# Routing inside the output projection, Wo prepared in attention's last batch, first loads on SyncE

**Profiler page.** One profiled execution on the slowest core, in us unless ns is written; L12 is line 12 of the kernel. 1 busy time (PEld: TensorE's weight loads), 2 busy tenths in 40 slices (PEclk: granted clock), 3 DMA queues, 4 the chain that ended last, 5 costly groups with the idle time before them and its releaser, 6 DMA issues. The chain is left out here.

```text
span 1859.6 us, 29535 instructions
## 1 busy us (share of the span) xinstructions
PE 1637.0 (88%) x11205; PEld 1464.5 (79%) x11206; DVE 1013.3 (54%) x2261; ACT 786.7 (42%) x1797; POOL 654.6 (35%) x690
## 2 busy tenths in 40 slices
PE   4799999999999999999999996896089999999980
PEld 1799998998999999999989995675067788888760
DVE  4667677677777677677687664755111111111115
ACT  2365665655556556556556554323011111111110
POOL 3122223223232332233232322121756625625506
PEclk8799999999999999999999998897589999999995
DMA  6740010010010010100100001871543323223019
GB/s 228 237 143 9 9 41 9 9 44 9 7 44 9 12 38 9 34 19 9 41 9 9 9 9 43 271 194 56 154 172 146 126 108 141 107 73 141 34 56 300
DMA packets 78213, 144.90 MB, mean 78 GB/s; under 512 B 8496, under 2 KB 46016, under 8 KB 78064
## 3 DMA queue, kind: packets, MB, share of 16 engines
q1 hardware_dynamic: 65566, 98.27, 16.9%
q0 software_dynamic: 10944, 43.05, 6.7%
q10 hardware_dynamic: 1586, 2.01, 0.4%
HBM read 93.50 MB, written 46.14 MB: 75 GB/s over the span
## 5 line engine op out<-in xcount | busy, mean ns | idle before, releaser
L1585 PE MATMUL ps_h<-w,x_slotsT 128*128 128x512 f32 x1152 | 275.3, 398 | 11.9 <-POOL w L1486 10.2
L558 POOL TENSOR_TENSOR prob<-ipa_exp,rsum 112x8 f32<-112x8 f32 x128 | 25.9, 202 | 721.8 <-DVE rsum L719 721.8
L694 DVE TENSOR_TENSOR pT_l<-ps_ring,pT_h 125x448 fp32r<-125x448 f32 x384 | 237.7, 620 | 68.6 <-ACT pT_h L611 67.9
L1585 PEld LDWEIGHTS ps_h<-w,x_slotsT 128*128 128x128 f32 x1152 | 217.8, 191 | 57.7 <-issue 10.9
L800 PE MATMUL ps_ring<-ident,prob 112*125 112x112 f32 x1536 | 228.6, 272 | 4.5 <-POOL prob L562 4.5
L562 POOL TENSOR_SCALAR prob<-prob,rsum 112x746 f32<-112x746 f32 x256 | 227.5, 902 | 0.0
L623 ACT ACTIVATE prob<-ps_s,nmax 112x746 f32<-112x746 f32 x256 | 226.0, 885 | 0.0
L800 PEld LDWEIGHTS ps_ring<-ident,prob 112*125 112x125 f32 x1536 | 208.1, 190 | 7.3 <-issue 6.5
L611 ACT CAST pT_h<-ps_ring 125x448 fp32r<-125x448 f32 x384 | 206.7, 539 | 13.5 <-PE ps_ring L800 4.9
L809 PE MATMUL ps_ring<-pT_h,V 125*128 125x224 f32 x768 | 181.4, 282 | 24.3 <-DVE pT_l L694 23.1
L809 PEld LDWEIGHTS ps_ring<-pT_h,V 125*128 125x128 f32 x768 | 148.9, 194 | 40.7 <-DVE pT_l L694 38.9
(11 more groups left out here) (206 smaller groups left out, 3306.4 us busy)
## 6 DMA issues: line engine op xcount, KB each, us to landing
stage<-in_L_ffn_c_fc POOLq DMA_DIRECT2D x6, 3072.0 KB, 11.5
slots_scratch<-zero SPq DMA_DIRECT2D x1, 15104.0 KB, 46.6
stage<-in_L_ffn_c_proj POOLq DMA_DIRECT2D x6, 1536.0 KB, 7.5
x_slots<-slots_scratch SPq DMA_DIRECT2D x34, 256.0 KB, 2.7
slots_scratch<-y SPq DMA_DIRECT2D x32, 256.0 KB, 2.0
oT_scratch<-oT SPq DMA_DIRECT2D x64, 112.0 KB, 2.3
o_raw<-oT_scratch SPq DMA_DIRECT2D x8, 896.0 KB, 10.0
stage<-in_L_ffn_c_fc SPq DMA_DIRECT2D x2, 3072.0 KB, 12.7
```

Of the source, the lines that this page charges most:

```text
L694: last = nc.vector.tensor_tensor(pT[1][at], ps[0:KC, 0:4 * TQ].rearrange("p (c n) -> p c n", c=4), pT[0][at].bitcast(F32), ALU.subtract)
L1585: mm = nc.tensor.matmul(ps_h[:, j], xT[:, a, c], W1[buf][:, m, c, j * 512:(j + 1) * 512], start=(n == 0), stop=(n == 3 * XC - 1))
```

**Starting point.**

| what | value |
|---|---|
| median of 3 runs | 1862.15 us |
| the profiled execution | 1861.21 us, its span 1859.6 us |
| TensorE (PE) busy | 1637.0 us, 88% of the span |
| VectorE (DVE) busy | 1013.3 us, 54% |
| ScalarE (ACT) busy | 786.7 us, 42% |
| GpSimd (POOL) busy | 654.6 us, 35% |
| PE busy from 1200 to 1270 us (projection) | 10.00 of every 10 us |
| PE busy from 1300 to 1350 us (routing) | 0.00 us |

**Computes.**

```python
# x (8, 224, 512), ctx (8, 750, 384); 16 heads of 64; 8 experts, 2 per token
q_in = xn @ Wq + lora(xn, q); k_in, v_in = the same of ctx[:, :746]     # xn = layernorm(x)
out  = attention(q_in, k_in, v_in) + attention(q_in, ipa @ Wk_ipa, ipa @ Wv_ipa)   # ipa = ctx[:, 746:]
x2   = x + out @ Wo + bo + lora(out, o)          # lora(t) = t @ down @ up * alpha / 32
xf   = layernorm(x2).reshape(1792, 512)
weights, idx = top_k(softmax(xf @ w_gate), 2)    # 2 of 8 experts
for each token and each of its 2 experts e:
    a, g = split(xf @ c_fc[e]); y = (silu(a) * g) @ c_proj[e]
out  = x2 + sum of weights * y
```

**Patch.**

- `prepare`: the loads of ctx and x for batch 0 are issued by SyncE behind the weight loads, no longer by ScalarE; the roundings of `up` go from GpSimd to ScalarE; the matmuls of the image keys and values move a few pieces later.
- `slots` gets a fixed region of 14 blocks of 128 rows for each expert (115 blocks in all, 59 before). It is cleared in eight parts, one in each batch of attention, by packets of 512 bytes (1,024 before).
- In the last batch of `attend`, Wo is loaded, merged with its LoRA part (items "d" and "w") and split; the first batch of `oT` is loaded and split there too.
- `project` and `route` become one block. A batch's tokens are ranked and scattered two batches behind its projection; running bases per expert take the place of the sums over all tokens. Expert 0's weights are split in the same block, expert 1's loaded. At the end a table maps each step to its block in `slots`.
- `experts` reads that table for each load and store of a step, and computes the softmax weights beside the first step.
- The scratch for dynamic DMA descriptors is set to 4096.

```diff
+BLOCKS = MAXSTEPS + 3
+ROOM = E * KMAX + 3
 # prepare
         def _(sp):
             load_weights("v")
+            for h in range(2):
+                for dst, rows in ctx_rows(ctx_raw, dram["ctx"][0], h):
+                    sp.dma_start(dst, rows).then_inc(ctx_loaded[h], 16)
+            sp.dma_start(x_raw[:], dram["x_pq"][0]).then_inc(x_loaded, 16)
         def _(pool):
-            pool.wait_ge(up_loaded, 3 * 16)
-            for n, j in enumerate((0, 2)):
-                for r in range(2):
-                    nc.gpsimd.tensor_scalar(up3[r * RANK:(r + 1) * RANK, j], up[:, j], 1.0, 1.0, ALU.mult, ALU.mult).then_inc(up_rounded, 1)
...
         def _(act):
+            up_highs(0)
-            for h in range(2):
-                for dst, rows in ctx_rows(ctx_raw, dram["ctx"][0], h):
-                    act.dma_start(dst, rows).then_inc(ctx_loaded[h], 16)
-            act.dma_start(x_raw[:], dram["x_pq"][0]).then_inc(x_loaded, 16)
             for i, (k, c, n, _, s, _) in enumerate(pieces):
+                if i == first_q + 2:
+                    up_highs(2)
 # attend, SyncE
+            def clear_slots(b):
+                rows = dram["slots"].rearrange("(p s) (h d) -> p (s h) d", p=P, h=4)[:, 4 * ZEROS[b]:4 * ZEROS[b + 1]]
+                sp.dma_start(rows, zero[:].rearrange("p (o d) -> p o d", o=1).to_broadcast((P, 4 * (ZEROS[b + 1] - ZEROS[b]), D // 4))).then_inc(zeroed, 16)
...
+                    if s == 3:
+                        clear_slots(b)
+                    if s == 5 and last:
+                        sp.wait_ge(item_ready, item_no(b, place[last]["k", PAIRS - 1, 1]) + 1)
+                        for i in range(2):
+                            h = slice(i * OC // 2, (i + 1) * OC // 2)
+                            sp.dma_start(wo_raw[:, h], dram["Wo"].rearrange("(c p) n -> p c n", p=P)[:, h]).then_inc(wo_loaded[i], 16)
 # attend, ScalarE, last batch (VectorE likewise, with wo_lows and o_lows)
+                    if last and u == 15:
+                        wo_highs(b, range(6, 8))
+                        o_highs(1)
                     high(items[j:])
+                    if last and u == 11:
+                        lora_highs()
+                    if last and u == 13:
+                        wo_highs(b, range(0, 2))
+                    if last and u == 14:
+                        wo_highs(b, range(2, 6))
+                        o_highs(0)
 # project, VectorE
+            def choose(g):
...
+                for i, T in enumerate(groups[g]):
+                    last = nc.vector.max(top[:, T], logits[:, T])
+                step(last)
+                for i, T in enumerate(groups[g]):
+                    last = nc.vector.max_index(idx[:, i], top[:, T], logits[:, T])
+                step(last)
...
+            def place(g):
...
+                dve.wait_ge(ranked, g + 1)
+                nc.vector.tensor_tensor(base[:, (g + 1) % 2], ps_r[:, n * E:(n + 1) * E], base[:, g % 2], ALU.add)
+                step(nc.vector.tensor_tensor(slot[:, 0:n], ps_r[:, 0:n * E].rearrange("p (n e) -> p n e", e=E),
+                                             base[:, g % 2].rearrange("p (o e) -> p o e", o=1).to_broadcast((TQ, n, E)), ALU.add))
...
+                nc.vector.tensor_copy(pos[:, :, t0:t1], posf[:, :, 0:n]).then_inc(pos_ready, 1)
...
+            dve.wait_ge(const_set, 5)
+            for b in range(B - 1):
+                low(b + 1, 0)
+                if b >= 2:
+                    choose(b - 2)
+                low(b + 1, 1)
+                residual(b * QT)
+                if b >= 2:
+                    place(b - 2)
+                    weights_low(b - 2)
+                residual(b * QT + 1)
+                norm(b)
+            choose(B - 3)
+            residual(NT - 2)
+            norm(B - 1)
+            place(B - 3)
+            weights_low(B - 3)
+            residual(NT - 1)
+            norm(B)
+            choose(B - 2)
+            choose(B - 1)
+            place(B - 2)
+            choose(B)
+            place(B - 1)
+            place(B)
+            step_table()
 # project, GpSimd
+            pool.wait_ge(late_loaded, 2 * 16)
+            add_bias(0)
+            for b in range(B):
+                if b + 1 < B:
+                    add_bias(b + 1)
+                if b >= 2:
+                    scatter(b - 2)
+            for g in range(B - 2, len(groups)):
+                scatter(g)
 # project, TensorE
+            for b in range(B):
+                multiply(b * QT)
+                if b >= 2:
+                    rank(b - 2)
+                if b >= 1:
+                    turn(b - 1)
+                multiply(b * QT + 1)
...
 # experts, SyncE
+            def rows(g):
+                k = sp.value_load(table[0:1, bass.ds(g + (2 * E + 1), 1)], min_val=0, max_val=ROOM - 1)
+                return slots[bass.ds(k, 1)].rearrange("o p d -> (o p) d")
 # kernel
-    nc = bacc.Bacc("TRN2", target_bir_lowering=False, num_devices=1)
+    nc = bacc.Bacc("TRN2", target_bir_lowering=False, num_devices=1, dynamic_dma_scratch_size=4096)
```

More of the change, by code:

```diff
@@ L64 @@
 KMAX = -(-TOKENS // STEP)
-ROOM = MAXSTEPS + KMAX + 1
+BLOCKS = MAXSTEPS + 3
+ROOM = E * KMAX + 3
+OC = ID // P
+XNS = 6
+XRS = 3
+KV_AT = 2 * XC * ID
+ZEROS = [ROOM * b // B for b in range(B + 1)]
 def ctx_rows(ctx_raw, src, h):
@@ L117, in prepare @@
         up_high = sem("up_high")
-        up_rounded = sem("up_rounded")
         up_split = sem("up_split")
@@ L200, in _, with up_highs @@
             nc.scalar.copy(down_h[:], down[:]).then_inc(down_high, 1)
+            def up_highs(j):
+                for r in range(2):
+                    last = nc.scalar.copy(up3[r * RANK:(r + 1) * RANK, j], up[:, j])
+                last.then_inc(up_high, 1)
             act.wait_ge(up_loaded, 3 * 16)
-            for r in range(2):
-                last = nc.scalar.copy(up3[r * RANK:(r + 1) * RANK, 1], up[:, 1])
-            last.then_inc(up_high, 1)
+            up_highs(1)
             for n, part in enumerate((keys_part, other_parts)):
@@ L319, in _ @@
                     turn_ictx()
[L320 to L323, removed]
+                if first_q + 2 <= i < first_q + 2 + 2 * CC:
+                    image_values(i - first_q - 2)
+                if i >= first_v:
+                    image_keys(i - first_v)
+            for pair in range(2 * CC, PAIRS):
+                image_keys(pair)
 def batch_schedule():
@@ L340, in slots @@
         now = lambda items: [(w, 0) for w in items]
+        late = (lambda items: [(w, 0) for w in items]) if last else (lambda items: [])
+        lora = [("w", c) for c in range(OC)]
         made = []
@@ L348, in slots @@
         u = 2 * (PAIRS - 2)
-        made.append(now(out(PAIRS - 3) + turn(u, 0) + query(PAIRS - 1) + turn(u, 1)) + then(ctx[0:2]) + now(turn(u, 2)) + then(ctx[2:4]))
+        made.append(now(out(PAIRS - 3) + turn(u, 0) + query(PAIRS - 1) + turn(u, 1)) + then(ctx[0:2]) + late([("d", 0)])
+                    + now(turn(u, 2)) + then(ctx[2:4]) + late([("d", 1)]))
         u += 1
-        made.append(then(ctx[4:6] + v0[:1]) + now(turn(u, 0)) + then(key(0, 0)) + now(turn(u, 1)) + then(key(0, 1)) + now(turn(u, 2)) + then(xs))
+        made.append(then(ctx[4:6] + v0[:1]) + now(turn(u, 0)) + then(key(0, 0)) + late(lora[0:1]) + now(turn(u, 1))
+                    + then(key(0, 1)) + late(lora[1:2]) + now(turn(u, 2)) + then(xs) + late(lora[2:4]))
         u += 1
-        made.append(now(out(PAIRS - 2) + turn(u, 0)) + then(query(0)) + now(turn(u, 1)) + then(v0[1:2]) + now(turn(u, 2)))
+        made.append(now(out(PAIRS - 2) + turn(u, 0)) + then(query(0)) + late(lora[4:5]) + now(turn(u, 1)) + then(v0[1:2])
+                    + late(lora[5:6]) + now(turn(u, 2)) + late(lora[6:8]))
         u += 1
@@ L360, in slots @@
             number += len(items)
-        assert number == ITEMS - (len(prologue) if last else 0)
+        assert number == ITEMS - (len(prologue) - 2 - OC if last else 0)
         return counted
@@ L365, in batch_schedule, with late_views @@
     return list(enumerate(prologue)), (slots(False), slots(True))
+def late_views(const):
+    w, rows = const["weights"], const["ctx_flat"]
+    at = lambda lo, n: w[:, lo:lo + n]
+    words, n = OC * N, OC * RANK
+    return {"o_l": [at(2 * i * words, words).rearrange("p (c n) -> p c n", n=N) for i in range(2)],
+            "o_h": [at((2 * i + 1) * words, words).rearrange("p (c n) -> p c n", n=N) for i in range(2)],
+            "wo_h": at(KV_AT, OC * D).rearrange("p (c d) -> p c d", d=D),
+            "wo_l": at(KV_AT + OC * D, OC * D).rearrange("p (c d) -> p c d", d=D),
+            "downT": at(KV_AT + 2 * OC * D, OC * P)[0:3 * RANK].rearrange("r (c p) -> r c p", p=P),
+            "down": rows[:, 0:n].rearrange("p (c r) -> p c r", r=RANK),
+            "down_h": rows[:, n:2 * n].bitcast(F32R).rearrange("p (c r) -> p c r", r=RANK),
+            "down3": rows[:, 2 * n:5 * n].rearrange("p (c t r) -> p c t r", t=3, r=RANK),
```

(181 more changed lines are left out.)

772 lines of the change are left out of this document (331 added, 441 removed).

**After the run.** The kernel now needs 1.8% less time.

The changed kernel takes 1829.47 us (median of 4 runs, 1828.23 to 1831.04) against 1862.3 us (median of 4 runs): ratio 0.9824, 95% interval 0.9807 to 0.9842. It is 33 us faster; 61 us were forecast.

A forecast was written before the change was run, and what follows sets the result against it. TensorE was to be kept busy almost everywhere, with VectorE setting the projection's pace. The middle takes 3 + 6 + 115 + 24 + 9 = 157 us instead of 206, 49 less; with the start 61 less: 1801 us, range 1780 to 1827.

The forecast's parts named there:

- the projection is VectorE's, 14 to 15 us a batch, 115 us for eight: Projection: VectorE, given routing and weight splits, takes 14 to 15 us a batch against TensorE's 13; 115 us for eight.
- The allowance of 6 us for entry, slow clock and a late o load: Middle of the kernel, from 1150: 6 us allowed for entry, slow clock and a late o load.
- The start: Before attention: SyncE instead of ScalarE issues the loads of ctx and x, so weight pieces run as they land; 12 us saved.
- The last batch of attention: End of attention: Wo's load, merge and split move in, where VectorE has room; the batch gets 3 us longer.
- From the projection's last product to the first expert product: End of the middle: 24 us to the last scatter and step table, then 9 us as before to the first product.
- Experts and combine as they are: The stages after the middle: experts and combine stay as they are, no change in time.
- The feared way to slower: VectorE and GpSimd block each other, all scatters stretch, projection waits: 130 us more, about 1930 us; slower given 0.04.

**Why the prediction was right in direction and wrong in size.**

**The main cause of the measured outcome.** Scatters and routing moved beside the projection, Wo's preparation out of the gap, and the start's loads off ScalarE gave about what was forecast of them, as the stages show, less 5.5 us lost in attention's last batch; 30 to 35 us went back into a new loop in the projection. Two buffers for o let the load of a batch start only when the batch two before is done; VectorE splits that load ahead of its routing, and TensorE waits for the routing. A batch took 21.5 us on average, of which 1.0 to 1.8 us were GpSimd holding up VectorE's routing. With VectorE's routing put ahead of the split, and nothing else changed, a batch took 13.85 us and the kernel 1799.32 us instead of 1829.47; with a third buffer for o and the order left alone, 13.85 us and 1794.44 us. The first of these lies near the forecast of 1801 us, which reckoned with busy times and lacked the loop; that it lies so near is partly luck, as the other misses below, up and down by 4 to 6 us, cancel.

**The step that failed: the projection is VectorE's, 14 to 15 us a batch, 115 us for eight.** It took 144.6 us from its first product to its last. The bound was formed by adding up VectorE's work, and VectorE wasn't the limit: its weight split done twice, 1.76 us more in each of six batches, made the three batches in the middle 0.3 us longer each and the kernel 4 us (1833.71 us), and with the loop opened all of its work fitted into 13.85 us. The allowance of 6 us for entry, slow clock and a late o load treated the load as a thing of the start; it came late for five of the eight batches. What was to be read from the whole change: before, o was loaded into a buffer of its own and split into two others, so the buffer was free as soon as it was split; the change splits in place, so the buffer is free only when the batch is projected, and the first item of a batch in VectorE's list waits for the load.

**The start: 12 us forecast, 15.6 measured.** The mechanism was right, the size a little low. With the loads put back on ScalarE alone, attention began 18.5 us later and the kernel took 1848.23 us, so this one part of the change is worth more than half of the measured gain.
**The last batch of attention: 3 us forecast, 8.5 measured.** The whole loss lies in this batch: its first output was stored 986.1 us after attention's beginning, against 986.3 before. VectorE had room over the batch, but not at its end. The timeline of the changed kernel:

```profile
1131.80 3.70 DVE L1268 TENSOR_TENSOR weights<-wo_raw,weights 128x512 fp32r<-128x512 f32 x6
...
1133.25 0.96 ACT L1106 CAST pT_h<-ps_ring 125x448 fp32r<-125x448 f32 x2
...
1135.41 1.77 DVE L1219 TENSOR_TENSOR pT_l<-ps_ring,pT_h 125x448 fp32r<-125x448 f32 x3
...
1137.33 0.53 PE L1380 MATMUL ps_ring<-pT_h,V 125*128 125x224 f32 x1 [4.13 <-DVE pT_l L1219]
```

Six low parts of Wo stand ahead of the last transposes' low parts, and TensorE waits 4.1 us for these, with the granted clock at 0.50 in that window. This was read from the trace; moving them wasn't tried, and how the 8.5 us divide among this wait, the slower clock and the added work isn't shown.

**From the projection's last product to the first expert product: 33 us forecast (24 and 9), 29.3 measured.** The routing's tail was shorter than counted, 17.7 us to the end of the last scatter's issue (1290.5 to 1308.2) instead of 24. The step after it was longer: 11.7 us from there to the first product instead of 9.1. There the DMA engines are full (share 1.03 from 1300 to 1310) with the weights of expert 1, which the change loads at that moment; that these delay the landing of the last scatters is argued, not tried.

**Experts and combine as they are: 3.8 us slower together.** No run isolates this.

**The feared way to slower** (every scatter stretched by VectorE to 10.64 us, and the projection waiting for them) didn't come about: the 32 scatters took 37.9 us of GpSimd, 1.18 us each on average and 2.26 us at most, and no product of the projection waited for one. The forecast's 130 us for it followed from no row either: 32 scatters of 10.64 us alone would be 340 us.

**What to carry to other kernels.**

Before adding up an engine's work as the bound of a pipelined loop, follow each buffer: what frees it, what that starts, and which list the arriving data stands first in. Whoever splits or works in place saves a buffer and moves the moment at which the next load may start from "read" to "used up"; then nothing that does not need the load should stand behind it in an in-order list, or there must be one more buffer. And in this kernel an engine on the critical path lost 16.53 us by issuing six loads behind others; an engine with nothing else to do issued them at no loss.

**What the runs showed of the hardware.**

Small VectorE operations with two inputs in SBUF, the on-chip memory, grew by far where GpSimd was adding at the same time. In the timeline of the changed kernel, the router's two comparisons took 1.20 us together and the sum 1.12 us while GpSimd added the bias, against 0.31 us and 0.17 us where GpSimd was only issuing scatters:

```profile
1200.49 2.52 POOL L566 TENSOR_TENSOR x_ring<-x_ring,bo_sb 112x512 f32<-112x512 f32 x2 [7.75 <-DMA x_ring<-in_x]
...
1200.68 1.20 DVE L683 TENSOR_TENSOR hot<-iota_e,idxf 112x16 f32<-112x16 f32 x2
1201.92 1.12 DVE L687 TENSOR_TENSOR both<-hot 112x16 f32<-112x16 f32 x1
...
1294.70 0.31 DVE L683 TENSOR_TENSOR hot<-iota_e,idxf 112x16 f32<-112x16 f32 x2
...
1295.05 0.17 DVE L687 TENSOR_TENSOR both<-hot 112x16 f32<-112x16 f32 x1
```

Together 1.8 us, they stood inside the loop in this batch; in the three after it, only the comparisons grew, to 1.27 or 1.28 us. With VectorE's routing put ahead of the split, the same operations took 0.26 us and at most 0.18 us in every full batch, and with a third buffer for o at most 0.32 us and 0.18 us. Two rows with the routing put ahead:

```profile
1200.33 0.26 DVE L683 TENSOR_TENSOR hot<-iota_e,idxf 112x16 f32<-112x16 f32 x2
1200.62 0.18 DVE L687 TENSOR_TENSOR both<-hot 112x16 f32<-112x16 f32 x1
```

So these operations no longer met GpSimd's additions. Another one did (a product of 112x16, twice, took 0.92 us at 1207.02 instead of 0.26), and TensorE didn't wait for it. Of the 7.6 us by which a batch in the loop was longer (21.5 against 13.85), 1.0 to 1.8 us thus were this hold-up, an estimate from these rows. The Trainium skill, in "SBUF — State Buffer", section "SBUF: two separate sides", says that VectorE and GpSimd share one pair of ports as an exclusive lock, which a VectorE operation with two SBUF inputs takes only against a GpSimd operation that reads SBUF; who starts first holds it for the whole instruction, and the other blocks fully. The trace agrees, as each of these operations lasted about until one of GpSimd's additions was over.
